# State-space layer and routed experts in one kernel: earlier gating of the second batch, a last round without table loads, and scatters that add to x2 in memory

### What is the reference?

```python
x = L0_attn_u                                     # (4, 1024, 128)
mod = (_silu(L0_c) @ L0_wmod).reshape(L0_c.shape[0], 6, 1, -1)   # sa, ca, ga, sb, cb, gb
h = _layernorm(x) * (1 + ca) + sa
x = x + ga * _L0_attn_ref(h, ...)                 # recurrence h = h * a_bar + x_t, layernorm: this is x2
h = _layernorm(x) * (1 + cb) + sb
x = x + gb * _L0_ffn_ref(h, ...)
# in _L0_ffn_ref, 8 experts, one for each token:
gate_scores = softmax(x @ Wg + bg); top1 = argmax(gate_scores)
y = (silu(x @ W1[top1] + b1[top1]) @ W2[top1] + b2[top1]) * gate_scores[top1]   # W1 128x512, W2 512x128
```

### Which lines change?

- Round 1 now chooses experts for batch 1 and places its rows before the third scan, and the first tile list is built right after that scan. The recurrence of the last batch moves in between the first tiles.
- In the last round 1/sqrt is computed by VectorE (a first guess from the bits and three steps of Newton's method), and the softmax's exponentials come from a tanh, which is in the same table set as silu. The last round's work is put between other tiles than before.
- W1 and b1 are first copied to one buffer in memory, so that a tile loads both at once; `bias1`, which copied b1 for each tile, goes.
- x2 is stored to the output batch by batch, and the scatters of the tiles add to it. The rows in the table are 258 numbers wide instead of 386, and `finish` is one instruction instead of two.
- Tile numbers and rows are read into registers four at a time. TensorE's loop over the tiles is written anew.

```diff
-    ALONE = 6
+    ALONE = 11
-    GROW, NW1, NB1, NOUT = 8, 3, 4, 6
+    GROW, AHEAD, NW1, NOUT = 8, 5, 4, 6
...
         def pre_bank(j):
-            return banks[2] if j < ALONE else banks[(3, 2)[j % 2]]
+            return banks[0] if j < ALONE else banks[(0, 3)[j % 2]]
         def y_bank(j):
-            return banks[6] if j < ALONE else banks[(4, 6)[j % 2]]
+            return banks[(6, 2)[j % 2]]
...  SyncE
             def load_w1(j):
-                sp.wait_ge(tiles_ready, list_of(j))
+                if j not in tile_expert:
+                    read_tiles(j)
+                if j == 0:
+                    sp.wait_ge(w1b_out, 32)
                 if j >= NW1:
-                    sp.wait_ge(pre_ps, j - NW1 + 1)
-                e = sp.value_load(etile_i[0:1, j:j + 1], min_val=0, max_val=NE - 1)
-                sp.dma_start(w1t[j % NW1][:, :], W1[bass.ds(e, 1), :, :].rearrange("o d h -> (o d) h")
+                    sp.wait_ge(hid_ready, j - NW1 + 1)
+                sp.dma_start(w1t[j % NW1][:, :], w1b[bass.ds(tile_expert[j], 1), :, :].rearrange("o d h -> (o d) h")
...
-            for j in range(4):
+            for j in range(AHEAD):
                 load_rows(j)
             for j in range(NT):
                 if j + NW1 < NT:
                     load_w1(j + NW1)
-                if j + 4 == NB:
-                    sp.wait_ge(ends_ready, 1)
-                    for e in range(NE):
-                        fill_after(e)
-                if j + 4 < NT:
-                    load_rows(j + 4)
+                if j == 3:
+                    store_x2(2)
+                if j == 10:
+                    store_x2(LAST)
+                if j + AHEAD == NB:
+                    fill_ends()
+                if j + AHEAD < NT:
+                    load_rows(j + AHEAD)
...  GpSimd
                 nc.gpsimd.indirect_dma_start(
                     out_rows, bass.IndirectOffsetOnAxis(ap=grow[j % GROW][:, TOK:TOK + 1].bitcast(I32), axis=0),
-                    outb[j % NOUT][:, :], None, bounds_check=NTOK - 1, oob_is_err=False).then_inc(stored[j % NOUT], 16)
+                    outb[j % NOUT][:, :], None, bounds_check=NTOK - 1, oob_is_err=False,
+                    compute_op=ALU.add).then_inc(stored[j % NOUT], 16)
             for g in range(LAST):
                 for t in range(TPG):
                     place(g, t)
-            for j in range(ALONE):
+            for j in range(9):
                 scatter(j)
             for t in range(TPG):
                 place(LAST, t)
                 if t % 2 == 1:
-                    scatter(ALONE + t // 2)
+                    scatter(9 + t // 2)
...  ScalarE
             turn_tile(0)
+            silu_tile(0)
             turn_tile(1)
-            silu_tile(0)
+            spread2(LAST, 0)
             turn_tile(2)
             silu_tile(1)
-            turn3(LAST)
-            turn_tile(3)
-            nc.scalar.preload_act_table_set(LOG_EXP)
-            rstd_3(LAST)
...
+            exponentials(LAST - 1)
+            spread2(LAST, 1)
+            for j in range(2, NT):
                 if j + 1 < NT:
                     turn_tile(j + 1)
                 silu_tile(j)
+                if j == 5:
+                    turn3(LAST, (0,))
+                if j == 6:
+                    turn3(LAST, (1,))
+                if j == 8:
+                    scale3(LAST, range(TPH))
+                if j == 9:
+                    scale3(LAST, range(TPH, TPG))
+                if j == 10:
+                    exponentials(LAST)
...  TensorE
             turn_tile(0)
+            turn_back(LAST)
+            up(0)
             turn_tile(1)
-            up(0)
+            mix(LAST, 0)
+            down(0)
+            turn_tile(2)
+            up(1)
+            mix(LAST, 1)
             count(LAST - 1)
-            for s in range(1, NT + 1):
-                if s == 2:
-                    turn2(LAST)
-                if s == 3:
+            down(1)
+            for j in range(2, NT):
+                if j + 1 < NT:
+                    turn_tile(j + 1)
+                if j == 6:
+                    turn2(LAST, (0,))
+                if j == 7:
+                    turn2(LAST, (1,))
+                if j == 8:
                     gate(LAST, (0, 1))
-                if s == 4:
+                if j == 9:
                     gate(LAST, (2, 3))
-                if s == 6:
+                if j == 12:
                     count(LAST)
-                if s + 1 < NT:
-                    turn_tile(s + 1)
-                if s < NT:
-                    up(s)
-                down(s - 1)
+                up(j)
+                down(j)
...  VectorE, the last round
+            scan_block(LAST)
+            choose(2)
+            shift(2)
+            finish(0)
+            ranks(2)
+            weight(2)
             finish(1)
             tile_list(2, NA, NB)
             finish(2)
+            residual(LAST)
+            rstd_2(LAST)
+            finish(3)
+            ln2(LAST, (0,))
+            finish(4)
+            ln2(LAST, (1,))
+            finish(5)
+            ln3(LAST)
+            finish(6)
+            rstd_3(LAST)
+            finish(7)
+            finish(8)
             choose(LAST)
+            finish(9)
             shift(LAST)
             ranks(LAST)
+            finish(10)
             weight(LAST)
             tile_list(LAST, NB, NT)
-            for j in range(6, NT):
+            for j in range(11, NT):
                 finish(j)
```

More of the change, by code:

```diff
@@ L39 @@
 LOG_EXP = "natural_log_exp_and_others"
+SILU_TANH = "silu_and_others"
+ROOT_BITS = 1597463007.0
 SKIP = 1 << 30
@@ L57, in adaln_block @@
     LAST = NG - 1
-    ALONE = 6
-    X2, WGT, TOK, GB = DM, 2 * DM, 2 * DM + 1, 2 * DM + 2
+    ALONE = 11
+    WGT, TOK, GB = DM, DM + 1, DM + 2
     ROW = GB + DM
-    GROW, NW1, NB1, NOUT = 8, 3, 4, 6
+    GROW, AHEAD, NW1, NOUT = 8, 5, 4, 6
+    WB = DH + HC
+    PAD = -NA % 4
     GW = DM + NE
@@ L143, in adaln_block @@
         sm3 = sb("sm3", [P, 2, 12, TPG])
-        sm2 = sb("sm2", [P, 2, 4, TPG])
+        sm2 = sb("sm2", [P, 2, 5, TPG])
         xn = sb("xn", [P, 2, TPG, DM])
@@ L161, in adaln_block @@
         lsum = sb("lsum", [P, 2, TPG])
+        lden = sb("lden", [P, TPG, NE])
         oh = sb("oh", [P, NG, NE, TPG + 1], F16)
@@ L179, in adaln_block @@
         tot_i = sb("tot_i", [P, NE], I32)
-        etile_i = sb("etile_i", [P, NT], I32)
-        row0_i = sb("row0_i", [P, NT], I32)
+        etile_i = sb("etile_i", [P, NT + PAD], I32)
+        row0_i = sb("row0_i", [P, NT + PAD], I32)
         grow = [sb(f"grow{i}", [P, ROW]) for i in range(GROW)]
-        w1t = [sb(f"w1t{i}", [P, DH]) for i in range(NW1)]
-        b1t = [sb(f"b1t{i}", [P, HC]) for i in range(NB1)]
+        w1t = [sb(f"w1t{i}", [P, WB]) for i in range(NW1)]
         hTt = [sb(f"hTt{i}", [P, P]) for i in range(2)]
         hid = [sb(f"hid{i}", [P, HC, P]) for i in range(2)]
-        y2 = [sb(f"y2{i}", [P, DM]) for i in range(2)]
         outb = [sb(f"outb{i}", [P, DM]) for i in range(NOUT)]
@@ L197, in adaln_block @@
         gb_out, filled = sem("gb_out"), sem("filled")
+        x2_out = [sem(f"x2_out{g}") for g in range(NG)]
+        b1c_ready, w1b_out = sem("b1c_ready"), sem("w1b_out")
         placed = [sem(f"placed{g}") for g in range(NG)]
@@ L243, in turn3_bank, with at, four @@
         def turn3_bank(g, h):
-            return turn[0] if g == LAST else turn[h]
+            return banks[5] if g == LAST else turn[h]
         def hg_bank(g, k):
-            return banks[(5, 3, 4, 5)[k] if g == LAST else (5, 6)[k % 2]]
-        def hTt_bank(j):
-            return banks[1] if j < ALONE else banks[j % 2]
+            return banks[(3, 4, 5, 3)[k] if g == LAST else (5, 6)[k % 2]]
+        hTt_bank = turn[1]
         def pre_bank(j):
-            return banks[2] if j < ALONE else banks[(3, 2)[j % 2]]
+            return banks[0] if j < ALONE else banks[(0, 3)[j % 2]]
         def y_bank(j):
-            return banks[6] if j < ALONE else banks[(4, 6)[j % 2]]
-        def before(j):
-            return j - 1 if j < ALONE else j - 2
+            return banks[(6, 2)[j % 2]]
         def list_of(j):
             return 1 if j < NA else 2 if j < NB else 3
+        def at(j):
+            return j if j < NA else j + PAD
+        def four(j):
+            lo = at(j)
+            end = at((NA, NB, NT)[list_of(j) - 1] - 1) + 1
+            return slice(lo, min(lo - lo % 4 + 4, end))
         block = ctx.enter_context(nc.Block())
@@ L301, in _ @@
                 sp.dma_start(W2s[:, e, :, :], W2[e].rearrange("(k p) d -> p k d", p=P)).then_inc(w2_in, 16)
+            sp.dma_start(w1b[:, :, 0:DH], W1).then_inc(w1b_out, 16)
+            sp.wait_ge(b1c_ready, 1)
+            sp.dma_start(w1b[:, :, DH:WB].rearrange("e p k -> p e k"), b1c[:, :, :]).then_inc(w1b_out, 16)
             sp.wait_ge(b2_parts, 3)
@@ L309, in _, with store_x2, read_tiles, read_rows @@
```

(249 more changed lines are left out.)

48 lines of the change are left out of this document (18 added, 30 removed).

### What did one profiled run look like?

How to read it: one execution, slowest core, us unless ns; L and a number is a source line. 1 busy time by engine, 2 the same in 40 slices (tenths; PEclk the granted TensorE clock), 3 DMA queues, 4 the chain that set the end, 5 groups by cost and what they waited for, 6 DMA issues and landing times. The chain is left out here.

```text
span 245.4 us, 4552 instructions
## 1 busy us (share of the span) xinstructions
PE 171.7 (70%) x1033; PEld 142.3 (58%) x1033; DVE 125.6 (51%) x465; ACT 114.5 (47%) x387; POOL 83.6 (34%) x114
## 2 busy tenths in 40 slices
PE   0828796882697559358469864792299999997920
PEld 0514753670585439247459753691299898886920
DVE  4957947598959979464554720231013433332320
ACT  2297388536626141364647541441045565555410
POOL 5830010002730740087113476333013444343340
PEclk9999987598559776955999998589569999999975
DMA  3798009200420356247335866565466777777200
GB/s 94 186 295 202 1 0 271 74 0 1 161 99 0 130 173 185 53 165 225 96 86 149 229 177 204 166 219 194 119 185 207 226 210 214 212 220 210 83 3 0
DMA packets 29731, 35.11 MB, mean 143 GB/s; under 512 B 4032, under 2 KB 22518, under 8 KB 29704
## 3 DMA queue, kind: packets, MB, share of 16 engines
q1 hardware_dynamic: 26176, 25.98, 39.2%
q0 software_dynamic: 3296, 8.43, 9.3%
q10 hardware_dynamic: 232, 0.40, 0.6%
HBM read 22.69 MB, written 10.46 MB: 135 GB/s over the span
## 5 line engine op out<-in xcount | busy, mean ns | idle before, releaser
L448 POOL DMA_INDIRECT out_x<-outb,grow x39 | 38.5, 986 | 74.5 <-DVE outb L1226 71.1
L582 ACT ACTIVATE hid<-bank,b1t 128x128 f32<-128x128 f32 x156 | 44.7, 370 | 40.1 <-PE bank L820 18.6
L820 PE MATMUL bank<-hTt,w1t 128*128 128x128 f32 x312 | 46.8, 299 | 11.4 <-ACT hid L582 8.3
L839 PE MATMUL bank<-W2s,hid 128*128 x312 | 49.4, 306 | 5.8 <-ACT hid L582 4.5
L442 POOL DMA_INDIRECT rows<-pay,dest x32 | 33.0, 1030 | 54.8 <-DVE pay L1159 46.0
L820 PEld LDWEIGHTS bank<-hTt,w1t 128*128 128x128 f32 x312 | 42.9, 213 | 12.6 <-issue 11.0
L839 PEld LDWEIGHTS bank<-W2s,hid 128*128 128x128 f32 x312 | 41.6, 208 | 8.9 <-issue 6.5
L1221 DVE SCALAR_TENSOR_TENSOR y<-bank,grow 128x128 f32<-128x128 f32 x39 | 13.7, 350 | 63.6 <-PE bank L839 56.4
L808 PE MATMUL bank<-ident,grow 128*128 128x128 f32 x39 | 11.9, 305 | 13.7 <-DMA grow<-rows 11.7
L574 ACT COPY hTt<-bank 128x128 f32<-128x128 f32 x39 | 10.7, 273 | 19.4 <-PE bank L808 18.9
L525 ACT ACTIVATE sq<-bank 128x128 bf16<-128x128 f32 x32 | 8.4, 278 | 17.9 <-PE bank L705 17.9
(11 more groups left out here) (215 smaller groups left out, 245.0 us busy)
## 6 DMA issues: line engine op xcount, KB each, us to landing
w1t<-in_L_ffn_W SPq DMA_DIRECT2D x39, 256.0 KB
grow<-rows SPq DMA_DIRECT2D x39, 193.0 KB
x<-in_L_attn_u SPq DMA_DIRECT2D x4, 512.0 KB, 5.4
W2s<-in_L_ffn_W SPq DMA_DIRECT2D x8, 256.0 KB, 5.5
pay<-modb SPq DMA_DIRECT2D x4, 512.0 KB, 5.4
rows<-blank SPq DMA_DIRECT2D x8, 193.0 KB
out_x<-outb,grow POOLq DMA_INDIRECT x39
rows<-pay,dest POOLq DMA_INDIRECT x32
```

The source lines that it names most:

```text
L448: nc.gpsimd.indirect_dma_start(out_rows, bass.IndirectOffsetOnAxis(ap=grow[j % GROW][:, TOK:TOK + 1].bitcast(I32), axis=0), outb[j % NOUT] ...
L582: i = nc.scalar.activation(hid[j % 2][:, k, :], pre_bank(j)[:, k * P:(k + 1) * P], ACT.Silu, bias=b1t[j % NB1][:, k:k + 1])
L820: i = nc.tensor.matmul(pre_bank(j)[:, k * P:(k + 1) * P], w1t[j % NW1][:, k * P:(k + 1) * P], hTt[j % 2][:, :], start=True, stop=True)
L839: i = nc.tensor.matmul(y_bank(j)[:, 0:DM], hid[j % 2][:, k, :], W2s[:, bass.ds(e, 1), k, :].rearrange("p o d -> p (o d)"), start=False, st ...
```

### How long did it take before?

| | |
|---|---|
| time, median of 3 runs (lowest to highest) | 248.42 us (248.22 to 250.77) |
| profiled execution: its own time, its span | 247.15 us, 245.4 us |
| mean granted TensorE clock | 0.843 of full speed |
| busy: TensorE matmul, VectorE, ScalarE, GpSimd | 171.7, 125.6, 114.5, 83.6 us |
| moved by DMA | 35.11 MB |

### Faster or slower?

The edit cost 9.9% of the run time.

The changed kernel takes 274.05 us (median, 270.79 to 275.54) against 248.41 us: the ratio is 1.099, with a 95% interval of 1.093 to 1.105. It is slower by 25.6 us. The profiled execution took 273.94 us, with a span of 272.2 us against 245.4 us.

The account below looks back on a forecast made before the run. TensorE bounds the kernel before from about 180 us; the new loop exposes the silu. Tile 2 near 105 us, 36 tiles 126, last products and wait 10, tail 14: span 255, plus 3 as time, 258 us (246 to 271).

Parts of the forecast that it names:

- The step of a tile: TensorE's loop: W2 product issued right behind its own W1 product exposes the silu; about 3.5 us a tile, 1.3 us more.
- The late tiles, about 28 us: Last 22 tiles: the exposed silu costs about 28 us, all on the path to the end.
- The earlier start, tile 2 near 105 us: First tiles: the new order starts them some 8 to 10 us earlier, tile 2 near 105 us.
- The last round's products and the wait, 10 us: Term of the sum beside 36 tiles at 3.5 us: last round's products and the expected wait, 10 us together.
- one wait of some 5 us at tile 16 or 17: Last batch's placing ends late, and the load of tile 16's W1 stands behind it in SyncE's queue; some 5 us.
- the gains: Before the last list, 9.2 us idle; about as much again in smaller waits and half clock earlier; earlier start, no table loads.
- The way to the other side: Tiles start as early as 93 us, wait ahead of last list vanishes: about 242 us; chance 0.07 of over 1% faster.
- Half clock for a while, by the gaps in the tiles: High side: TensorE, with a gap in each tile, may be granted half clock for a while; no size given.

### Why the prediction had the direction and the mechanism right, and the size wrong

The forecast was 258 us (246 to 271); 274.05 us was measured. The main cause of the measured outcome is the one that was named: TensorE now issues a tile's W2 product right behind its own W1 product, and so waits 1.16 us for the silu in each tile. With that one thing put back and all else of the change kept, the kernel takes 231.68 us, and its span is 42.0 us shorter; done alone in the kernel before, it makes the kernel take 280.56 us, with a span 32.1 us longer. So the rest of the change is a gain of 15 us (a span of 230.2 us against 245.4 us before), which a loop without overlap turns into a loss (272.2 us).

- **The step of a tile.** It was put together from four pieces of the trace: W1 product to silu, silu, silu to W2 product, W2 product to the next W1 product, 3.5 us in all. Measured: 3.47 us. Right. TensorE runs its products in the order in which they are issued, so a W2 product that waits for ScalarE keeps the next W1 product waiting too: one that starts at 209.75 us had its rows by 206.75 us, and yet it comes behind the W2 product of 208.65 us. The Trainium skill states this order (TensorE: Matmul & The Clock Gate, The mechanism: "strict FIFO, no reordering"), and this trace agrees: the idle ahead of the W1 products is 1.2 us in all, that ahead of the W2 products 55.9 us.
- **The late tiles, about 28 us.** Measured 24.6 us from tile 17 to tile 38. Right in kind and a little high: 21 steps grow by 1.23 us each, 25.8 us. Half clock at the start of the list adds 2.1 us, and 3.4 us go off, because the kernel before was itself that much above 21 steps of 2.25 us, where the forecast saw no idle time.
- **The earlier start, tile 2 near 105 us.** Measured 101.7 us against 114.1 us. A little too careful.
- **The last round's products and the wait, 10 us.** This is the step that failed. The forecast added this term to 36 even steps between tile 2 and the last tile, and it measured about 31 us; the other terms came out within 4 us. From tile 2 to tile 38 are 156.6 us, of which 36 steps at 3.48 us are 125.3 us. Some 4 us of the rest are the products of the last round. The rest lies beside the placing of the third and of the fourth batch: the W1 products of tile 3 and tile 6 start at 105.1 and 130.2 us, which is 14.7 us above three normal steps, and those of tile 14 and tile 18 at 161.3 and 188.4 us, 13.2 us above four. Each time TensorE stands for 5 to 10 us, and the next tiles run at half clock (W2 products of 2.07 us instead of 1.15 us). The forecast had one wait of some 5 us at tile 16 or 17, and put it down to the load of a W1 behind the placing in SyncE's queue; ahead of the rows of tile 17 the measured wait is 2.79 us. The kernel before has such waits beside its placing as well (3.3 us ahead of a W2 product near 151 us), and the forecast counted them among the gains.
- **What causes that wait.** The store of x2 of the third batch is issued 2 us ahead of it (109.32 us; TensorE stands from 111.47 us), but with that store left out the wait is 10.40 us, as with it. With the placing of the third batch issued 13.7 us later, behind the output of five tiles, the wait at tile 4 goes and one of 8.16 us comes at tile 7. So it belongs to the placing; what in the placing causes it stays open. These waits explain why the forecast was too low, not why the kernel is slower than before: with the loop put back they remain (5.54 us at tile 5, 11.81 us ahead of the last list), and that kernel is still 6% faster.
- **The way to the other side.** For 242 us the sum needs tile 2 near 93 us and no wait ahead of the last list. Tile 2 came at 101.7 us, a wait of 2.79 us was left there, and the waits in between took more than the earlier start gained.
- **Half clock for a while, by the gaps in the tiles.** Not so: from 189 to 264 us full clock was granted, with a gap in each tile. From tile 2 on half clock came only behind the waits of 10.51, 5.79 and 2.79 us.

The same loss is larger in the changed kernel (42.0 us of span) than in the kernel before (32.1 us): in the late tiles it is 27.2 and 24.7 us, in the early ones 14.7 and 9.1 us. A likely reason, which was not tried, is that the kernel before waits there for other things, table loads and rows, under which part of the exposed silu is hidden.

### What carries over to other kernels?

Where a product, an activation and a second product form a chain for each tile, look first at the order in which TensorE's stream names them: the second product of a tile belongs behind the first product of the next. The price of the other order is the activation and the hand-overs to ScalarE and back, less what TensorE still has to do meanwhile: here 1.23 us for every tile, more in all than the rest of the change gained. When a stream is written anew for other reasons, compare the step of one tile before and after. A sum that has the step right can still be off by the waits in the stretch ahead of it: look in the trace before for waits that stand beside the same neighbour (here the placing scatters), and keep them in the sum unless the change takes the neighbour away.

### What did the runs show of the hardware that was not expected?

- While GpSimd issues the eight indirect scatters of a batch to memory (about 1.27 us apart), and for 4.6 us after, TensorE's results reach the other engines late: in the changed kernel ScalarE's copy comes 7.6 us behind the transpose that it needs, and VectorE goes on in the same moment. TensorE's own records have that transpose at its usual time, so they do not tell whether TensorE ran late or only its signals came late. The wait moved with the scatters when they were moved.
- In the late tiles of the changed kernel TensorE kept full clock with a gap of 1.16 us in every 3.48 us. The stretches of the changed kernel (us, then busy us of each engine, the granted clock, DMA share and GB/s):

```profile
118.00:131.00 13.00, 7.92 (x35) 7.51 (x36) 5.52 (x20) 3.09 (x12) 4.38 (x4) 0.50 0.46 89
...
189.00:264.00 75.00, 48.68 (x375) 42.93 (x373) 7.38 (x21) 28.99 (x103) 33.64 (x22) 1.00 0.47 102
```

  The granted clock is 1.00 (2.4 GHz) in the long stretch, of whose 75 us TensorE is busy for 48.68, and 0.50 (1.2 GHz) in the 13 us that hold the end of the wait of 10.51 us and the tiles right behind it.
- The output scatter of a tile, 128 rows of 512 bytes, holds GpSimd for 1.56 us where it adds to memory and for 0.98 us where it only writes. At a step of 2.25 us both stay off the path, as the runs with and without the adding show.
